# A mixture-of-experts router without its tie handling in the main path, with new instruction orders and PSUM banks from the third turn on

## What was changed

The router's logits, probabilities and remainders get SBUF tensors of their own, and the bank of `ffn.lg` is free after `route1`. In the main path the first choice is `logit >= 0` (a new step `ffn.first` on POOL), the remainder `(logit < 0) * prob`, and the second choice `rest >= its largest`; ranks are no longer used. Were two experts tied, more than two would be marked. So POOL adds up all marks (`both`, `ties`), and the flag at the end sends a kernel with ties to the general path, which keeps the ranks. The flag's steps, which stood in the lists some turns before the end, are now the last entries of PE and DVE. Three biases of ACT are immediates instead of columns of a tensor. The lists of all engines and the banks are new from the third turn on, and a "!" behind an entry of TensorE makes it wait for its banks before it waits for its inputs.

```diff
         under_col = sb("under_col", [P, 1])
-        two_col = sb("two_col", [P, 1])
-        ln_col = sb("ln_col", [P, 1])
-        eps_col = sb("eps_col", [P, 1])
         rank = sb("rank", [TOUT, GB, NX])
...
+        logit, prob, rest, key, ties, both = (sb(n, [TOUT, GB, NX]) for n in ("logit", "prob", "rest", "key", "ties", "both"))
+        tie_sum = sb("tie_sum", [TOUT, 1])
...
-            "pe": ("prep.w0:0/0 A.xT:0/2 prep.w1:0/1 A.row:0/0 B.xT:0/2 B.row:0/2 prep.qkvp:0/0 A.z:0/2 B.dpre:0/4 "
...
-                    "att.proj:13/4 att.s0:14/0,6 D.c:15/2 ffn.cen:13/4 ffn.g_0:12/2 ffn.h2_1:12/6 att.y0:14/0 "
-                    "ffn.var:13/1 ffn.g_1:12/2 att.cen:15/4 ffn.h1_2:12/6 att.var:15/4 att.s2:14/2,0 att.s1:14/6,4 "
-                    "prep.flag:15/2 att.y2:14/0 att.rs:15/2 ffn.h2_2:12/4 ffn.rs:13/0 att.qk:15/6 ffn.g_2:12/2 "
...
+                    "ffn.h2_1:14/0! ffn.var:15/4 ffn.h1_2:14/6! ffn.g_2:14/4! ffn.rs:15/2 ffn.g_1:14/0! ffn.rh:15/2 ffn.h2_2:14/6 "
+                    "ffn.lg:15/2 ffn.h1_0:15/0! ffn.h1_1:15/6! ffn.h1_2:15/2! ffn.h2_0:15/0 ffn.o:14/5 ffn.gT:15/0 ffn.h2_1:15/6 "
+                    "ffn.g_0:15/0 ffn.g_1:15/4 ffn.oT:14/3! ffn.h2_2:15/0! ffn.g_2:15/2! ffn.o:15/2 ffn.oT:15/7 prep.flag:15/2"),
...
+                    "B.y:15 D.y:13 C.y:14 C.pooled:14 D.three:14 A.y:15 ffn.first:11 D.du:14 A.pooled:15 B.pooled:15 C.three:15 "
+                    "ffn.split:11 att.qe:13 C.du:15 D.y:14 C.y:15 C.pooled:15 ffn.first:12 D.three:15 ffn.split:12 D.du:15 "
+                    "att.qe:14 D.y:15 ffn.first:13 att.qe:15 ffn.split:13 ffn.first:14 ffn.split:14 ffn.first:15 ffn.split:15"),
...
-                 "ffn.rh": (2, "act ffn.rh"), "ffn.lg": (1, "dve ffn.top"), "ffn.gT": (1, "act ffn.gateT"),
+                 "ffn.rh": (2, "act ffn.rh"), "ffn.lg": (1, "dve ffn.route1"), "ffn.gT": (1, "act ffn.gateT"),
...
-                 "dve ffn.top": ["sum", "rsum", "key0", "kmax0", "oh0", "rest", "m1", "eq1", "key1", "kmax1", "oh1", "diff"],
-                 "pool ffn.split": ["w1", "w", "gate", "hi", "mid", "rest", "lo"]}
+                 "dve ffn.top": ["sum", "rest", "rsum", "m1", "diff", "oh1"],
+                 "pool ffn.split": ["w1", "w", "gate", "hi", "mid", "rest", "lo", "both", "ties"]}
...
+        FIRST = {tuple(entry.split("/")[0].split(":")) for entry in ORDER["pe"].split() if entry[-1] == "!"}
...
-        def router(g, k):
-
-            n_at = 64 * ("lg", "pr", "key", "rsum").index(k)
-            o_ = out_of("ffn.lg", g)[0:TOUT, 0]
-            return o_[:, n_at:n_at + GB] if k == "rsum" else o_[:, n_at:n_at + GB * NX].rearrange("m (b e) -> m b e", e=NX)
+        def logits_made(g):
+
+            return out_of("ffn.lg", g)[0:TOUT, 0, 0:GB * NX].rearrange("m (b e) -> m b e", e=NX)
...
+                if s == "first":
+                    need(g_, "dve ffn.shift")
+                    need(g_, "pool ffn.ties", back=1)
+                    if g_ < NG:
+                        g.tensor_scalar(oh0[:], logit[:], 0.0, None, ALU.is_ge).then_inc(me, 1)
+                    else:
+                        g.memset(tick_pool[:, 0:1], 0.0).then_inc(me, 1)
                 if s == "split":
                     wide = [TOUT, GB, 3, NX]
                     need(g_, "act ffn.topexp", "dve ffn.oh1")
                     g.tensor_tensor(gate[:], oh1[:], st[:, 6, :, None].broadcast_to([TOUT, GB, NX]), ALU.mult).then_inc(me, 1)
-                    need(g_, "pool ffn.w1")
+                    need(g_, "pool ffn.w1", "pool ffn.first")
                     g.tensor_tensor(gate_rest[:], oh0[:], gate[:], ALU.add).then_inc(me, 1)
                     need(g_, "pool ffn.w", "act ffn.toprec")
                     g.tensor_tensor(gate[:], gate_rest[:], st[:, 3, :, None].broadcast_to([TOUT, GB, NX]), ALU.mult).then_inc(me, 1)
                     g.tensor_tensor(gate_rest[:], gate[:], part[0][:, :, 0], ALU.subtract).then_inc(me, 1)
                     need(g_, "pool ffn.rest")
                     g.tensor_tensor(part[2], gate_rest[:][:, :, None, :].broadcast_to(wide), part[1], ALU.subtract).then_inc(me, 1)
+                    g.tensor_tensor(both[:], oh0[:], oh1[:], ALU.add).then_inc(me, 1)
+                    need(g_, "pool ffn.both")
+                    g.tensor_tensor(ties[:], ties[:], both[:], ALU.add).then_inc(me, 1)
...
-                    a.activation(ln_rows[w][:], out_of(f"{u}.var", g)[:, 0, 0:TOUT], ACT.Ln, bias=eps_col[:]).then_inc(me, 1)
+                    a.activation(ln_rows[w][:], out_of(f"{u}.var", g)[:, 0, 0:TOUT], ACT.Ln, bias=LN_EPS).then_inc(me, 1)
...
-                    a.activation(qk_norm[:], qk_norm[:], ACT.Exp, bias=ln_col[:], scale=-0.5).then_inc(me, 1)
+                    a.activation(qk_norm[:], qk_norm[:], ACT.Exp, bias=12.0 * LN2, scale=-0.5).then_inc(me, 1)
...
-                                 bias=two_col[0:TOUT], scale=0.5 ** 0.5).then_inc(me, 1)
+                                 bias=2.0, scale=0.5 ** 0.5).then_inc(me, 1)
...
-                    lg, pr = (router(g, k) for k in ("lg", "pr"))
-                    a.activation(pr, lg, ACT.Exp).then_inc(me, 1)
+                    need(g, "dve ffn.sum", "dve ffn.rest", back=1)
+                    a.activation(prob[:], logit[:], ACT.Exp).then_inc(me, 1)
...
+                if (f"{u}.{s}", str(g)) in FIRST:
+                    for job in PAIRED.get(f"{u}.{s}", (f"{u}.{s}",)):
+                        bank(g, job)
...
+            v.memset(ties[:], 0.0).then_inc(made, 1)
...
-                    dve.wait_ge(c, 7)
+                    need(g, "pool ffn.ties")
+                    v.tensor_reduce(tie_sum[:], ties[:].rearrange("m b e -> m (b e)"), AX_X, ALU.add).then_inc(c, 1)
+                    dve.wait_ge(c, 8)
+                    ts(tie_sum[:], tie_sum[:], 2.0 * GB * NG + 0.5, None, ALU.is_gt).then_inc(c, 1)
+                    dve.wait_ge(c, 9)
+                    tt(flag_sum[0:TOUT], flag_sum[0:TOUT], tie_sum[:], ALU.add).then_inc(c, 1)
+                    dve.wait_ge(c, 10)
...
+            def chosen(g, to, name, made_key):
+
+                q, n_q = sem(f"ties_{name}"), 3 * (g - NG)
+                made_key.then_inc(q, 1)
+                dve.wait_ge(q, n_q + 1)
+                v.tensor_reduce(st[:, 0], key[:], AX_X, ALU.max).then_inc(q, 1)
+                dve.wait_ge(q, n_q + 2)
+                tt(to[:], key[:], spread(st[:, 0]), ALU.is_equal).then_inc(q, 1)
+
             def experts(g, u, s):
                 norm(g, u, s)
 
                     ins.then_inc(me, 1)
                     need(g, f"dve ffn.{name}")
 
-                if s in ("route1", "top"):
-                    lg, pr, key, rsum = (router(g, k) for k in ("lg", "pr", "key", "rsum"))
                 if s == "route1":
                     need(g, "pe ffn.lg")
+                    lg = logits_made(g)
                     step(v.tensor_reduce(st[:, 0], lg, AX_X, ALU.max), "mx")
-                    tt(lg, lg, spread(st[:, 0]), ALU.subtract).then_inc(me, 1)
+                    need(g, "act ffn.prexp", "dve ffn.rest", "pool ffn.first", back=1)
+                    tt(logit[:], lg, spread(st[:, 0]), ALU.subtract).then_inc(me, 1)
                 if s == "top":
                     need(g, "act ffn.prexp")
-                    need(g, "pool ffn.w", "act ffn.topexp", back=1)
-                    step(v.tensor_reduce(st[:, 1], pr, AX_X, ALU.add), "sum")
-                    step(v.reciprocal(rsum, st[:, 1]), "rsum")
-                    step(stt(key, lg, 0.0, rank[:], ALU.is_ge, ALU.mult), "key0")
-                    step(v.tensor_reduce(st[:, 7], key, AX_X, ALU.max), "kmax0")
-                    step(tt(oh0[:], key, spread(st[:, 7]), ALU.is_equal), "oh0")
-                    step(stt(pr, oh0[:], -4.0, pr, ALU.mult, ALU.add), "rest")
-                    step(v.tensor_reduce(st[:, 4], pr, AX_X, ALU.max), "m1")
-                    step(tt(key, pr, spread(st[:, 4]), ALU.is_ge), "eq1")
-                    step(tt(key, key, rank[:], ALU.mult), "key1")
-                    step(v.tensor_reduce(st[:, 7], key, AX_X, ALU.max), "kmax1")
-                    step(tt(oh1[:], key, spread(st[:, 7]), ALU.is_equal), "oh1")
-                    stt(st[:, 5], st[:, 4], -1.0, rsum, ALU.add, ALU.mult).then_inc(me, 1)
+                    v.tensor_reduce(st[:, 1], prob[:], AX_X, ALU.add).then_inc(me, 1)
+                    if g < NG:
+                        stt(rest[:], logit[:], 0.0, prob[:], ALU.is_lt, ALU.mult).then_inc(me, 1)
+                    else:
+                        need(g, "pool ffn.w", "pool ffn.ties", back=1)
+                        chosen(g, oh0, "first", stt(key[:], logit[:], 0.0, rank[:], ALU.is_ge, ALU.mult))
+                        dve.wait_ge(sem("ties_first"), 3 * (g - NG) + 3)
+                        stt(rest[:], oh0[:], -4.0, prob[:], ALU.mult, ALU.add).then_inc(me, 1)
+                    need(g, "dve ffn.sum")
+                    v.reciprocal(st[:, 7], st[:, 1]).then_inc(me, 1)
```

(24 more changed lines are left out.)

## What the kernel has to compute

```python
rh = jax.nn.relu(features @ router_w1 + router_b1)
expert_logits = jax.nn.softmax(rh @ router_w2 + router_b2, axis=-1)
top_w, top_i = jax.lax.top_k(expert_logits, TOP_K)          # TOP_K = 2 of 6
routing_weights = jax.nn.softmax(top_w, axis=-1)
...
h = _L0_tok_ref(x, ...)                                      # three SSM layers
h = h + _L0_attn_ref(_layernorm(h), ...)
h = h + _L0_ffn_ref(_layernorm(h), ...)
```

## Where the time went without the edit

| | before |
|---|---|
| time, median of 3 | 646.54 us (645.55 to 648.94) |
| span of the profiled execution, which is its own time | 644.8 us |
| PE busy | 572.2 us, 89% |
| DVE busy | 540.6 us, 84% |
| ACT busy | 525.0 us, 81% |
| POOL busy | 423.5 us, 66% |
| last store issued, last `fin` on DVE begun | 637.41 us, 634.46 us |

### Its profile

How to read it: one execution, slowest core, us unless ns; L and a number is a source line. 1 busy time by engine, 2 the same in 40 slices (tenths; PEclk the granted TensorE clock), 3 DMA queues, 4 the chain that set the end, 5 groups by cost and what they waited for, 6 DMA issues and landing times.

```text
span 644.8 us, 22886 instructions
## 1 busy us (share of the span) xinstructions
PE 572.2 (89%) x9531; PEld 302.5 (47%) x9531; DVE 540.6 (84%) x1019; ACT 525.0 (81%) x1044; POOL 423.5 (66%) x549
## 2 busy tenths in 40 slices
PE   3777778999999999999999999999999999999972
PEld 2333234545455555455445455455545545545431
DVE  5898999999899899989898999999898987764441
ACT  1345668989899999998898998999999888888761
POOL 7758899788867677768567766767686755423110
PEclk9998879999999999999999999999999999999998
DMA  3432222221220213230211212220221001000001
GB/s 78 83 82 63 65 59 59 61 52 31 52 48 20 56 43 77 47 74 14 69 31 45 55 44 61 58 47 15 68 49 29 5 8 31 17 14 14 2 14 29
DMA packets 77575, 28.52 MB, mean 44 GB/s; under 512 B 69271, under 2 KB 77463, under 8 KB 77463
## 3 DMA queue, kind: packets, MB, share of 16 engines
q1 hardware_dynamic: 71290, 25.92, 17.6%
q10 hardware_dynamic: 6173, 1.05, 0.9%
HBM read 13.25 MB, written 3.05 MB: 25 GB/s over the span
## 4 chain that ended last, share of the span: by engine, by line
PE 44%; ACT 19%; DVE 17%; POOL 9%; issue 5%; DMA 2%; ACTq 2%; SPq 1%; POOLq 0%; DVEq 0%
PE ring L1274 7%; PE ring L1353 5%; ACT pm L1057 5%; PE ring L1366 4%; PE ring L1461 4%; DVE ring L1714 3%; PE ring L1260 3%; PE ring L1432 2%; PE ring L1441 2%; ACT hid L1100 2%; PE ring L1229 2%; PE ring L1249 2%; PE ring L1336 1%; PE ring L1412 1%; DVE carry_C L1710 1%
## 5 line engine op out<-in xcount | busy, mean ns | idle before, releaser
L1057 ACT ACTIVATE pm<-ring,two_col 93x744 f32<-93x744 f32 x128 | 107.4, 873 | 10.0 <-PE ring L1353 9.0
L1353 PE MATMUL ring<-q_exp,qk 32*93 32x372 f32 x512 | 56.4, 507 | 7.7 <-ACT ln_rows_a L1021 1.1
L1821 DVE TENSOR_TENSOR hidw<-hid,ring 128x744 f32<-128x744 f32 x48 | 44.3, 922 | 19.1 <-PE ring L1422 11.5
L911 POOL TENSOR_TENSOR q_exp<-qk,mask_q 128x1488 f32<-128x1488 f32 x16 | 42.9, 2683 | 22.2 <-DVE qk L1772 22.2
L1366 PE MATMUL ring<-pm,v 97*32 97x93 f32 x2048 | 53.7, 245 | 1.2 <-ACT pm L1057 0.4
L1100 ACT ACTIVATE hid<-ring,b_col 128x372 f32<-128x372 f32 x96 | 49.3, 568 | 1.5 <-PE ring L1441 0.9
L1366 PEld LDWEIGHTS ring<-pm,v 97*32 97x32 f32 x2048 | 42.4, 109 | 15.3 <-ACT pm L1057 3.4
L1107 ACT ACTIVATE hid<-ring,b_col 128x744 f32<-128x744 f32 x48 | 42.2, 879 | 8.9 <-PE ring L1432 6.4
L1432 PE MATMUL ring<-hid,w 64*64 64x372 f32 x384 | 40.3, 489 | 3.2 <-ACT hid L1100 2.7
L896 POOL TENSOR_TENSOR base_C<-base_C,carry_C 128x744 f32<-128x744 f32 x16 | 28.5, 1781 | 20.1 <-DVE carry_C L1723 9.5
L1441 PE MATMUL ring<-nrm_f,w 64*64 64x372 f32 x384 | 40.0, 486 | 0.2
(11 more groups left out here) (368 smaller groups left out, 1755.4 us busy)
## 6 DMA issues: line engine op xcount, KB each, us to landing
xin_A<-in_x_dram SPq DMA_DIRECT2D x62, 93.0 KB
xin_B<-in_x_dram SPq DMA_DIRECT2D x62, 93.0 KB
x_A<-x_A SPq DMA_DIRECT2D x32, 93.0 KB, 2.4
x_B<-x_B SPq DMA_DIRECT2D x32, 93.0 KB, 2.2
x_C<-x_C SPq DMA_DIRECT2D x32, 93.0 KB, 2.2
out_dram<-osb SPq DMA_DIRECT2D x15, 186.0 KB
x_D<-x_D SPq DMA_DIRECT2D x32, 46.5 KB, 2.2
w<-in_L_ffn_expert_w_dram SPq DMA_DIRECT2D x6, 48.0 KB
```

Of the source, the lines that this page charges most:

```text
L1057: a.activation(pm[q % 2][h][0:TOUT].rearrange("m a j n -> m a (j n)"), out_of(f"att.s{q}{h}", g)[0:TOUT, :, 0:COLS], ACT.Square, bias=two_ ...
L1353: ins = mm(o[h][0:TOUT, b, 0:COLS], qk[r:r + 32, 1, q * TOUT:(q + 1) * TOUT], q_exp[r:r + 32, q].rearrange("p j n -> p (j n)"), start=True ...
L1821: tt(hidw[k][:], hid2[:], out_of(f"ffn.g_{k}", g)[:, :, 0:COLS], ALU.mult).then_inc(me, 1)
```

## Expected

The prediction took TensorE to bound the steady part, and each step's latency to count in the last 45 us. From 646.5 us it took 1.4 (last router) and 5 (steady part), giving 640.1; it predicted 640 us, range 633 to 648.

## Timing with the edit

Run time stayed within half a per cent, down by 0.34%.

The changed kernel takes 645.21 us as the median of 16 runs, the kernel before 646.45 us beside it: a ratio of 0.9966 (0.9954 to 0.9977). The medians lie 1.2 us apart; the ratio, which is formed from all executions, makes it 0.34% or 2.2 us faster. One of the 16 executions took 2,711.31 us: it is left out of the ratio, no trace of it was kept, no other execution of any kernel here shows the like, and its cause is open (that the general path ran in it would be one way to such a time, and is not shown). The forecast was 640 us. The time lies in the range, but the gain is a third of the one forecast, and it falls into the class "within 0.5%", which had a chance of 0.18.

A forecast was written before the change was run, and what follows sets the result against it.

The forecast's parts named there:

- within 0.5%: Whole kernel: time within 0.5% of the kernel before, chance 0.18; faster by more had 0.68, slower by more 0.14.
- The opening is as it was: Opening, before the first `mid`: not stated in the prediction, whose sum has no term for it.
- TensorE bounds the steady part; less VectorE work, a bank freed earlier and lists made for it recover a quarter of its 20 us of idle time, 5 us.: Steady part: TensorE busy 58.69 and 56.91 of 60 us; only its idle time, some 20 us, is recoverable; 5 us gained.
- The immediates of ACT change no work.: ACT steps with a constant bias: immediates change no work, so the sum has no term for them.
- Six fewer steps are 1.4 us of VectorE a turn.: Router step `top`: twelve dependent DVE instructions become six, saving 1.4 us of DVE a turn, 23 us over 16 turns.
- 1.4 us at the last router.: Last router, on the path to the end: its gates hold TensorE before the transpose; 1.4 us gained.
- The flag at the end stays hidden.: After the last `fin`: about 3 us of flag steps and branch hide beside over 7 us of output and store.
- GpSimd's order might cost half a us a turn, and give 651 us.: Rival, in-order POOL: `first` delays TensorE's work, half a us over 13 turns; slower by over 0.5% had chance 0.14.
- Bank waits first: TensorE's lists: no term of its own; new lists counted within the 5 us of the steady part.

## Review

### Why the prediction was right in its direction and wrong in its size

**The main cause.** The changed kernel is only 2.2 us faster (645.21 us, ratio 0.9966) because it drops three small bias columns from SBUF, and with them moves the tensors behind. One, two or three unused tensors put in their place (the three with their memsets, the others without), and nothing else changed, give 640.1, 639.5 and 638.6 us (ratios 0.9869, 0.9858, 0.9870 with half-widths of about 0.0023). So the rest of the change carries a gain of 8.4 to 9.2 us, and the placement takes 5.1 to 6.6 us of it by the times, 6.2 to 7.0 by the ratios.

The traces show where it begins. The first weights are waited for 11.4 us in place of 10.4, a second load comes late too, and VectorE is 2.0 us behind at 23 us; the second `x_A` (ACT's copy of unit A's input) is 3.0 us late, by turn 3 the lag is 5.3 us, and at the end 7.0. On the way a pair of small VectorE steps (`row_w`) meets two memsets of GpSimd (1.80 and 0.52 us) and takes 2.60 us in place of 0.52; but a later pair takes 1.23 us in place of 3.32, so this collision is a mark of the late opening and not what is left of it. Four traced kernels with the changed kernel's placement all show it (first wait 11.3 to 11.5 us, that pair 2.60 us), seven with another place none (10.3 to 10.8 us, 0.52 us). The page "SBUF — State Buffer" of the Trainium skill, section "SBUF: two separate sides", says that GpSimd and some VectorE instructions (those in a two-port mode, or with two inputs in SBUF against a GpSimd instruction that reads it) take one shared pair of ports as an exclusive lock for the whole instruction, and the other one waits. The trace agrees: the pair ended at 25.88 us, 0.05 us after the second memset's end at 25.83.

Why the loads come later at this one placement isn't settled. A start at a multiple of 64 bytes was tested and isn't it. Nor is it the place of the two late loads' own targets: in a kernel with twelve router steps, which puts one more small tensor ahead of them, they start 32 bytes further on, as with one unused tensor, and the opening was late all the same (11.3 us). The tensors from the dropped columns to the router's new ones are left, and no run told these apart.

**"The opening is as it was" (not said, but taken for granted: the sum had no term for it).** This is the step that failed. The lists begin with the same entries, but `mid` of turn 0 (the step of VectorE that ends attention) came at 134.2 us, not 129.5. The +4.7 us took most of the 6.1 us that the rest gave.

**"TensorE bounds the steady part; less VectorE work, a bank freed earlier and lists made for it recover a quarter of its 20 us of idle time, 5 us."** This step failed too, and that its size was near is luck. From `mid` 0 to `mid` 11 it was 378.7 us in place of 382.1, and 378.0 with three spare columns, 3.4 and 4.1 us less. But with the bias columns back in use, and the opening early, router and lists alone made it 380.9 us, 1.2 less, and the whole kernel 1.8 us faster (644.79 us, ratio 0.9972, 0.9955 to 0.9990), where the sum had 6.4 us for them. Most of the gain came from the immediates, which the sum had at nothing. Nor did it come out of TensorE's idle time: in that stretch this was 16.3 us before and 16.0 after, and its busy time fell from 365.8 to 362.7 us. And it isn't TensorE alone that sets the pace: with six more small VectorE steps a turn in the new lists the kernel took 671.77 us, 26.6 us more, for 27.3 us more of VectorE.

**"The immediates of ACT change no work."** Wrong. The three kinds of ACT steps with such a bias became shorter: the square `pm` of attention from 873 to 782 ns, its norm `qk_norm` from 449 to 352, the two logarithms `ln_rows` from 341 and 337 to 252 and 251. By these, 128 x 0.091 + 16 x 0.097 + 16 x 0.175 is 16 us of ACT; its busy time fell by 13.4 us where nothing else was changed (525.0 to 511.6). With the immediates alone the kernel before took 643.89 us (0.9941), 3.8 us less; in the changed kernel with an early opening they are worth 6.2 us (638.62 against 644.79 us with the columns in use). So the forecast of 640 us is near the 638.62 us of the kernel with an early opening only because this missing term and the oversized one for router and lists nearly cancel. The page "ScalarE: Activation LUTs" of the Trainium skill, section "What ACT_TABLE_LOAD costs", says that a bias of one value a partition, read by a pointer, adds about 93 ns to an ACTIVATE over an immediate. The trace agrees, with 86 to 97 ns.

**"Six fewer steps are 1.4 us of VectorE a turn."** Right in the number of steps, but VectorE lost 14.6 us and not the 23 us forecast for 16 turns. The 23 us count the spacing of the steps, 0.24 us; by their 0.21 us of busy time it would have been 20. The step that makes the remainder took 207 ns with an operand in PSUM; with both in SBUF it takes 194 ns at best, but 471 ns as a mean, as single ones of the 16 stand beside GpSimd's operations (the longest, 2.63 us, ended 0.07 us behind the last of three such). That is 4.2 us; the small rest was not followed. What the forecast didn't see is that the shorter router pays only in lists made for it. With old lists and spare columns, router and immediates took 647.24 us, 3.4 us more than the immediates alone (643.89), 4.1 by the ratios; in the new lists they took 638.62. What it is in the old lists that costs this was not isolated.

**"1.4 us at the last router."** Right, and a little small: from the router's first sum to the gates it is 1.27 us in place of 3.13, 1.9 us less. The whole tail behind the last `mid` is 2.4 us shorter. A wait of the last output for its buffer is gone as well, since the last but one output is written earlier: in the kernel before the output copies `osb` waited 5.4 us in sum, and the last, from the end of TensorE's transpose at 635.73 us to `osb` at 636.79, is the 1.1 us that counted. Against that TensorE's last large group of matmuls (`ffn.o`) took 3.40 us in place of 2.10, with a granted clock of 0.59 of full speed, so mostly at the lower of its two levels, where it was 1.00 before; TensorE had stood idle for 2.21 us shortly ahead of it.

**"The flag at the end stays hidden."** Right: the flag (`flag_i`) is written at 636.50 us, 0.5 us after the last store is issued, and the span ends at 643.5.

**"GpSimd's order might cost half a us a turn, and give 651 us."** No such loss shows. The new step `ffn.first` leaves GpSimd idle ahead of it for 32.3 us in sum, but with three spare columns the time was still 638.62 us.

**"Bank waits first".** The forecast gave it nothing of its own; with the inputs waited for first the kernel took 645.68 us (0.9976 against 0.9966), a difference within the noise.

### What to carry to other kernels

When a tensor is dropped or added, compare the first 50 us of the traces before anything else, even where no instruction of the opening has changed: a placement is part of the change, and an unused tensor of a few bytes is the control for it. A total near the forecast proves none of its terms: put each part back alone, in a kernel with the same opening, and compare it with its term. In this pipeline, whose engines are all near full, a lag from the opening was handed on to the end, and the shortened router paid only with lists made for it. Put a constant bias of ACT into the instruction.

### What the runs showed of the hardware that was not expected

- One or two unused tensors in SBUF ahead of the others changed the time by 5.1 and 5.7 us of 645, with the same instructions (three, with their memsets, by 6.6). The first sign is a load waited for 10.3 to 10.8 us or 11.3 to 11.5 us. The place of the late loads' own targets is not what decides it.
- An ACTIVATE with an immediate bias is 86 to 97 ns shorter than with a column, for 93 elements a partition (341 to 252 ns) as for 744 (873 to 782 ns).
- A SCALAR_TENSOR_TENSOR of 93x48 with both operands in SBUF took 194 ns at best, 298 as the median, and once 2.63 us, beside 0.93, 0.82 and 0.83 us of GpSimd in a row. With an operand in PSUM the same step took 207 ns as a mean.
- TensorE's granted clock in the first 60 us was 1.00 of full speed before, 0.90 in the changed kernel and 0.86 with the immediates alone, which was early all the same (`mid` of turn 0 at 129.3 us). So a lower clock was not what made the opening late.
